# Another order of queries, rows and maxima in the second attention of a two-layer kernel

### What is the reference?

```python
def _L1_xattn_ref(q, k, v, Wq, Wk, Wv, Wfc, bfc):
    qh = (q @ Wq.T).reshape(N, S_, HEADS, HEAD_DIM).transpose(0, 2, 1, 3)
    kh = (k @ Wk.T).reshape(N, S_, GROUPS, HEAD_DIM).transpose(0, 2, 1, 3)
    vh = (v @ Wv.T).reshape(N, S_, GROUPS, HEAD_DIM).transpose(0, 2, 1, 3)
    kh = jnp.repeat(kh, GROUP_HEADS, axis=1)
    vh = jnp.repeat(vh, GROUP_HEADS, axis=1)
    score = jnp.einsum('bhqd,bhkd->bhqk', qh, kh) / math.sqrt(HEAD_DIM)
    attn = jax.nn.softmax(score, axis=-1)
    out = jnp.einsum('bhqk,bhkd->bhqd', attn, vh)
    return out.transpose(0, 2, 1, 3).reshape(N, S_, EMBED) @ Wfc.T + bfc

x = x + _L0_xattn_ref(_layernorm(x), ctx, ctx, ...)
x = x + _L0_ffn_ref(_layernorm(x), ...)
x = x + _L1_xattn_ref(_layernorm(x), ctx, ctx, ...)
x = x + _L1_ffn_ref(_layernorm(x), ...)
```

### What was edited?

The same instructions are done in another order on TensorE, ScalarE and VectorE. The rows of a batch are now three steps ahead of it (they were two); the queries of batch t + 2 come right after the first pair of products of step t, and their high and low parts ahead of exponentials 2 and maximum 4; maxima 5, 6 and 7 come in a row before the split; maximum 0 of batch t + 2 is taken before the shifts and maximum 1 behind them; the residual moves behind the shifts.

```diff
@@ turn_rows(b), project(b)
-                if b > 3:
-                    pe.wait_ge(b_x, b - 3)
+                if b > 4:
+                    pe.wait_ge(b_x, b - 4)
-                pe.wait_ge(b_ts, min(b + 4, B))
+                pe.wait_ge(b_ts, min(b + 5, B))
@@ TensorE
             def attention_step(t):
-                if t > 0:
-                    turn_sums(t - 1)
-                for u in (2, 3):
+                def pair(u):
                     by_key(t, u)
                     if t + 1 < B:
                         score(t + 1, u)
+
+                pair(2)
                 if t + 2 < B:
-                    turn_rows(t + 2)
-                by_key(t, 4)
-                if t + 1 < B:
-                    score(t + 1, 4)
+                    queries(t + 2)
+                pair(3)
+                if t > 0:
+                    turn_sums(t - 1)
+                pair(4)
+                if t + 3 < B:
+                    turn_rows(t + 3)
+                pair(5)
+                weigh(t, 0)
                 if t > 0:
                     turn_heads(t - 1)
-                if t + 2 < B:
-                    queries(t + 2)
-                by_key(t, 5)
-                if t + 1 < B:
-                    score(t + 1, 5)
-                weigh(t, 0)
-                by_key(t, 6)
-                if t + 1 < B:
-                    score(t + 1, 6)
+                pair(6)
+                pair(7)
                 if t > 0:
                     project(t - 1)
-                by_key(t, 7)
-                if t + 1 < B:
-                    score(t + 1, 7)
                 weigh(t, 1)
+                if t + 2 < B:
+                    score(t + 2, 0)
                 if t + 1 < B:
                     turn_maxima(t + 1)
                 if t + 2 < B:
-                    score(t + 2, 0)
                     score(t + 2, 1)
@@ TensorE, ahead of the steps
+            turn_rows(2)
+            score(1, 0)
             turn_maxima(0)
-            score(1, 0)
             score(1, 1)
@@ ScalarE
             def attention_step(t):
-                for u in range(4):
-                    exponentials(t, u)
+                exponentials(t, 0)
+                exponentials(t, 1)
                 if t + 2 < B:
-                    copy_rows(t + 2)
+                    query_high(t + 2)
+                exponentials(t, 2)
+                exponentials(t, 3)
+                if t + 3 < B:
+                    copy_rows(t + 3)
                 exponentials(t, 4)
+                exponentials(t, 5)
                 if t > 0:
                     copy_heads(t - 1)
-                if t + 2 < B:
-                    query_high(t + 2)
-                for u in range(5, GROUPS):
-                    exponentials(t, u)
+                exponentials(t, 6)
+                exponentials(t, 7)
...
+            copy_rows(2)
             for t in range(B):
@@ VectorE
             def attention_step(t):
                 if t + 1 < B:
-                    maxima(t + 1, (0, 1))
+                    maxima(t + 1, (2,))
                 if t == 0:
+                    rows(3)
                     combine(3)
                     several(dve.bn_stats(stat[:, b, :], X[:, b, :]) for b in range(4, B))
                     norm_vars(4, B)
-                else:
-                    normalise(t - 1)
                 if t + 1 < B:
-                    maxima(t + 1, (2, 3, 4))
+                    maxima(t + 1, (3,))
                 if t + 2 < B:
                     query_low(t + 2)
                 if t + 1 < B:
-                    maxima(t + 1, (5, 6))
-                if t == B - 1:
-                    dve.wait_ge(n_bn, 2 * B - 2)
-                    norm_vars(0, B - 2)
+                    maxima(t + 1, (4,))
                 if t > 0:
-                    residual(t - 1)
-                if t == 0:
-                    rows(3)
+                    normalise(t - 1)
                 if t == 1:
                     norm_roots(4, B)
                 if 0 < t < B - 3:
                     rows(t + 3)
                 if t + 1 < B:
-                    maxima(t + 1, (7,))
+                    maxima(t + 1, (5, 6, 7))
                     split_maxima(t + 1)
+                if t == B - 1:
+                    dve.wait_ge(n_bn, 2 * B - 2)
+                    norm_vars(0, B - 2)
+                if t + 2 < B:
+                    maxima(t + 2, (0,))
+                if t + 1 < B:
                     shifts(t + 1)
+                if t > 0:
+                    residual(t - 1)
+                if t + 2 < B:
+                    maxima(t + 2, (1,))
@@ VectorE, ahead of the steps
+            rows(2)
+            maxima(1, (0,))
             shifts(0)
-            rows(2)
+            maxima(1, (1,))
```

### Where does the old version spend its time?

One profiled execution on the slowest core, in us unless ns is written; L12 is line 12 of the kernel. 1 busy time (PEld: TensorE's weight loads), 2 busy tenths in 40 slices (PEclk: granted clock), 3 DMA queues, 4 the chain that ended last, 5 costly groups with the idle time before them and its releaser, 6 DMA issues.

```text
span 689.7 us, 8448 instructions
## 1 busy us (share of the span) xinstructions
PE 583.6 (85%) x2776; PEld 465.9 (68%) x2776; DVE 375.9 (55%) x787; ACT 209.2 (30%) x411; POOL 62.7 (9%) x74
## 2 busy tenths in 40 slices
PE   5968639898989644788878678999999999999996
PEld 4755339898989532444444456888888888888885
DVE  4875401111111049767775456776777666767775
ACT  3631302222222223654445341222222222222221
POOL 4000720000000075111110010000000000000000
PEclk9987859999999955889898999999999999999999
DMA  9900641636362011000020005333334444333331
GB/s 285 352 8 1 230 182 33 264 119 267 114 271 87 23 41 41 10 8 16 8 78 0 1 17 143 108 106 106 106 106 117 125 121 115 107 106 106 106 108 61
DMA packets 30358, 72.50 MB, mean 105 GB/s; under 512 B 5176, under 2 KB 19895, under 8 KB 29314
## 3 DMA queue, kind: packets, MB, share of 16 engines
q1 hardware_dynamic: 25666, 67.05, 30.6%
q10 hardware_dynamic: 3136, 2.95, 1.3%
q0 software_dynamic: 1536, 2.26, 1.1%
HBM read 61.07 MB, written 12.06 MB: 106 GB/s over the span
## 4 chain that ended last, share of the span: by engine, by line
PE 72%; DVE 14%; issue 4%; DMA 4%; ACT 3%; POOL 2%; SPq 0%; ACTq 0%; POOLq 0%; DVEq 0%
PE bank L886 25%; PE bank L897 13%; PE bank L682 9%; PE bank L693 9%; PE bank L772 3%; DVE mxs L1411 2%; DVE qs L1402 2%; POOL slot_x L487 2%; PE bank L744 2%; PE bank L755 2%; ACT qs L1072 1%; DMA X<-in_x 1%; DVE qs L1427 1%; DVE X L1385 1%; PE bank L626 1%
## 5 line engine op out<-in xcount | busy, mean ns | idle before, releaser
L886 PE MATMUL bank<-xts,pws 128*128 128x512 f32 x792 | 190.4, 389 | 2.8 <-DVE sg L1547 2.8
L886 PEld LDWEIGHTS bank<-xts,pws 128*128 128x128 f32 x792 | 148.5, 188 | 34.4 <-DVE sg L1547 3.6
L897 PE MATMUL bank<-its,pws 128*128 128x512 f32 x396 | 100.5, 389 | 0.6 <-DVE its L1556 0.6
L897 PEld LDWEIGHTS bank<-its,pws 128*128 128x128 f32 x396 | 74.2, 188 | 16.4 <-DVE its L1556 1.0
L682 PE MATMUL bank<-xsT,ew 128*128 128x192 f32 x352 | 73.7, 335 | 5.5 <-DVE xsT L1361 5.5
L693 PE MATMUL bank<-hh,ew 128*128 128x192 f32 x352 | 72.4, 330 | 0.1
L1043 ACT ACTIVATE hh<-bank,ew 128x192 f32<-128x192 f32 x88 | 37.0, 420 | 113.5 <-PE bank L682 113.2
L1506 DVE TENSOR_TENSOR pws<-pw,pws 128x768 fp32r<-128x768 f32 x33 | 31.6, 958 | 65.3 <-ACT pws L1126 65.2
L1126 ACT ACTIVATE pws<-pw 128x768 fp32r<-128x768 f32 x33 | 27.9, 846 | 128.5 <-DMA pw<-in_pairs 128.5
L682 PEld LDWEIGHTS bank<-xsT,ew 128*128 128x128 f32 x352 | 60.6, 195 | 6.6 <-issue 3.5
L1151 ACT ACTIVATE sg<-bank 128x512 f32<-128x512 f32 x66 | 38.9, 590 | 76.9 <-PE bank L886 76.9
(11 more groups left out here) (218 smaller groups left out, 585.9 us busy)
## 6 DMA issues: line engine op xcount, KB each, us to landing
ew<-in_experts SPq DMA_DIRECT2D x8, 2822.5 KB, 9.4
wb<-rwT_d SPq DMA_DIRECT2D x66, 256.0 KB, 4.3
pw<-in_pairs SPq DMA_DIRECT2D x33, 384.0 KB, 3.3
slot_x<-yg SPq DMA_DIRECT2D x1, 3456.0 KB, 12.6
slot_y<-yg SPq DMA_DIRECT2D x1, 3456.0 KB, 22.8
xs<-slot_x SPq DMA_DIRECT2D x8, 128.0 KB, 9.0
slot_y<-ys ACTq DMA_DIRECT2D x8, 128.0 KB, 3.7
qs<-qs SPq DMA_DIRECT2D x8, 128.0 KB, 2.3
```

Source lines behind the costliest of these rows:

```text
L886: mm = pe.matmul(bank[4 + 2 * n + h][:, :], pws[a][:, w, at:at + P], xts[x][:, k, h * HALF:(h + 1) * HALF], start=(k == 0 and (a, x) == PA ...
L897: mm = pe.matmul(bank[2 * n + h][:, :], pws[a][:, w, at:at + P], its[x][h][:], start=False, stop=stop and (a, x) == PASSES[-1], skip_group ...
```

### What were the times without the change?

| | us |
|---|---|
| median of 3 runs | 688.74 |
| lowest and highest | 685.87, 691.02 |
| the profiled execution's own time | 691.51 |
| its span in the profile | 689.7 |
| TensorE busy in the span | 583.6 (85%) |
| VectorE busy | 375.9 (55%) |
| ScalarE busy | 209.2 (30%) |
| mean granted TensorE clock | 0.916 |

### What was expected?

TensorE was taken to bound the second attention's steps; gains of 5.5 us in five full steps, about 0.7 in the sixth and 0.3 in the ramps made 6.5 us less: 682.2 us, range 676.0 to 687.5.

### Did it help?

Change in run time: +3.9%.

The changed kernel takes 717.59 us (median of 10 runs, 714.46 to 722.49), the kernel before 690.64 us beside it: a ratio of 1.0386 (of the means), 95% interval 1.0345 to 1.0427. It is slower by 27.0 us. The profiled execution took 711.81 us, with a span of 710.0 us, 20.3 us longer than the span before; it was quicker than each of the ten, so its trace shows 6.6 us less of the loss than the medians do.

The account below looks back on a forecast made before the run.

Parts of the forecast that it names:

- the sum: Second attention: VectorE's 10.9 us plus the high-part wait sets about 12.2 us a full-clock step; net gain 0.9 to 1.3 us.
- the wait before the turned maxima: TensorE's idle time before the turn of the maxima, 8.3 us in six steps; expected to go, 1.4 us a step.
- The wait for the shifts: TensorE's wait before the first by-key product, about 1.0 us a step; expected to stay and grow 0.2 to 0.4 us.
- By-key product 4: TensorE product that may wait an estimated 0.3 us, as exponentials 2 and 3 stand behind the queries' high part.
- the ramps: Part of the forecast gain outside the five full steps and the shorter sixth: 0.3 us.
- The clock: Granted clock in the second attention's middle steps, 0.79 to 1.00; could rise with fewer gaps, giving several us.
- The adverse case: Early high part delays exponentials 2 and 3 by 1.58 us, low part delays maximum 4, clock 0.79: 2 us more, 690.5.

### Why was the prediction wrong?

The prediction was 682.2 us (676.0 to 687.5), 6.5 us faster than the 688.74 us known then; the changed kernel takes 717.59 us, 27.0 us slower than the kernel before (690.64 us, ratio 1.0386, 1.0345 to 1.0427).

The main cause is a wait that the sum did not have. The change puts the turn of rows three batches ahead in the middle of TensorE's step, and leaves VectorE's `rows` behind the queries' low part, maximum 4 and the normalisation. TensorE stood there for 9.1 us in the four steps that have such rows (steps 1 to 4, where the trace has 19.9 us of its loss). With `rows` alone moved ahead of the low part the kernel took 696.94 us, which gives back 20.7 of the 27.0 us. With `rows` left late, and only TensorE's turn and ScalarE's copy moved back by two pairs, it took 699.58 us, 18.0 us back.

About half of those 20.7 us is not the wait's own length. The granted clock fell within each wait and stayed at 0.50 (the 1.2 GHz level) for 4.9 to 5.7 us of unbroken work behind it. With `rows` moved ahead, steps 1 to 4 lost 8.7 us of TensorE's idle time and 9.7 us of its busy time for the same work. Ten useless products in each wait, with the order unchanged, kept the clock at 1.00 behind it and brought 717.59 down to 707.61 us: 10.0 us that the lower clock had cost. The Trainium skill, "TensorE: Matmul & The Clock Gate", Part 1, says that the throttled level is the default and that activity releases it; the traces agree, as the useless products show (a clock of 1.00 against 0.50 behind the turn of the rows, which came at the same point of the step).

Point by point:

- That TensorE bounds the step and idles some 2.7 us of it, mostly in two places, held for the kernel before.
- That the wait before the turned maxima would go, held: 8.3 us before, none in the trace after. It did not show as a shorter step, though. Step 6, with neither rows nor queries, took 10.64 us in place of 12.09, but at a clock of 1.00 in place of 0.86; with `rows` moved ahead the same order had the clock at 0.86 there and took 12.10 us.
- The wait for the shifts was to grow by 0.2 to 0.4 us a step. It grew from 1.0 to 1.7 us (7.0 to 11.8 us over seven), since maximum 0 of the batch after also stands ahead of the shifts. With it behind them the wait was 8.0 us and the kernel took 714.35 us, 3.2 us less; the intervals overlap.
- By-key product 4 was to wait 0.3 us a step for exponentials behind the high part. It waited 0.8 to 1.4 us in each of five steps, 5.4 us in all; another 3.2 us of waiting for exponentials, at by-key product 2, was not foreseen. But to put exponentials 2 and 3 first did not help (721.80 us): it delayed the high part, and the wait for rows grew from 9.1 to 16.5 us.
- The step that failed is "VectorE's 10.9 us plus the wait for the high part sets about 12.2 us": VectorE's work was added up, and the order in it was not held against TensorE's, so that the wait at the turn of the rows stood in the sum as nothing. It was 2.2 to 2.4 us a step. An engine that is busy 10.66 us of a 20.36 us step does not bound it by its sum; it did so by what it did first. The Trainium skill, "TensorE: Matmul & The Clock Gate", Part 2, says that matmuls stay in program order, only weight loads being pulled ahead. The trace agrees: the by-key product and score 5, next in the program, began at 338.47 us, behind the turn of the rows for which TensorE had waited (338.13 us). Nor did 12.2 us come out with the wait for rows gone: with `rows` moved ahead, steps at a clock of 1.00 took 14.40 us, TensorE being idle for 3.8 of them, most of it for the shifts (1.7 us) and for exponentials (1.8 us).
- The sum did not follow from its own terms either. A wait of 1.4 us gone, less 0.2 to 0.4 us at the shifts and 0.3 us for exponentials, is 0.7 to 0.9 us a step, and 0.9 to 1.3 was taken.
- The start was to gain (0.3 us for the ramps). It lost: from the split of the maxima of batch 0 to the shifts it took 6.6 us in place of 3.9, since the turn of the rows of batch 2 now stands ahead of the turn of the maxima and TensorE waited 5.5 us for those rows.
- The clock was named as what could rise with fewer gaps. It fell to 0.75 in steps 2 to 4, where the kernel before had 0.79 to 0.88.
- The adverse case, 690.5 us, named the exponentials and the low part, not rows, and took the clock at 0.79; both made it too small.

What stays open: with `rows` early the kernel is still 6.3 us over the kernel before. Its trace has the larger waits for the shifts (11.4 us), for exponentials (8.2 us) and at the turn of the heads (1.7 us), 22.0 us in all its waits of these steps against 18.0 us before. Ahead of them it keeps the loss of 2.8 us at the start, between the split and the shifts of batch 0. That these are the rest of the loss was read from the trace and not tried one by one; steps 1 to 4 themselves are only 1.5 us longer there than before (61.6 against 60.1 us). The try to take two of the waits away as well (rows early, maximum 0 behind the shifts and exponentials first, 701.10 us) did not recover it: 9.9 us of waiting stood at the turn of the heads, behind the late normalisation.

### What carries over to other kernels?

When work is moved on one engine of several that run in fixed orders, write down for each transfer between them where its producer now stands and when, and where its consumer stands; the busy sums say nothing of an operation that needs nothing and still comes late. An operation with its inputs long ready and a consumer early in the step (here 0.40 us of `rows`) belongs ahead of the chain that waits for others. A new wait on a nearly full TensorE can cost more than its length: here 9.1 us of waiting cost 20.7 us, about half of it by the lower clock behind it.

### What did the runs show of the hardware?

A wait of TensorE of 2.2 to 2.4 us, behind another of 1.0 to 1.4 us and one product and score between them, had the granted clock fall within it, in all four cases. The clock then stayed at 0.50 for 4.9 to 5.7 us, although TensorE was busy all through them. Forty products of 256 columns (four times about 1.35 us), put into the waits, made the whole kernel 10.0 us faster.

With `rows` early, steps of the same work took 14.40 us at a clock of 1.00 and 16.14 us at 0.79, one after the other, so the length of a single step in one trace can differ by 1.7 us with no difference in what it does.
